# Cross-attention scores on four row tiles of 32, a new order of the batches' work, and the gathered rows of the last batch by a product with a selection matrix

**Profiler page.** How to read it: one execution, slowest core, us unless ns; L and a number is a source line. 1 busy time by engine, 2 the same in 40 slices (tenths; PEclk the granted TensorE clock), 3 DMA queues, 4 the chain that set the end, 5 groups by cost and what they waited for, 6 DMA issues and landing times.

```text
span 441.6 us, 8130 instructions
## 1 busy us (share of the span) xinstructions
PE 400.9 (91%) x2636; PEld 312.2 (71%) x2636; DVE 313.8 (71%) x709; ACT 177.4 (40%) x278; POOL 111.3 (25%) x169
## 2 busy tenths in 40 slices
PE   4799998999999999999999999999987985999970
PEld 3578666977887797789779778977864843645650
DVE  2852487479679967977896798789778833467783
ACT  1623245545635653462565356347413421221210
POOL 3023410103311130322023031302311436142225
PEclk9999998999999999999999999999998996899985
DMA  8900010002011201201020120100010103311000
GB/s 284 363 31 26 7 48 2 1 7 73 2 49 17 66 24 28 74 0 48 6 71 24 27 75 0 48 7 24 24 30 26 50 30 100 79 32 45 24 1 25
DMA packets 26192, 20.95 MB, mean 47 GB/s; under 512 B 13297, under 2 KB 22009, under 8 KB 26042
## 3 DMA queue, kind: packets, MB, share of 16 engines
q1 hardware_dynamic: 24872, 17.83, 13.5%
q0 software_dynamic: 576, 1.31, 1.2%
q10 hardware_dynamic: 722, 1.53, 1.0%
HBM read 13.48 MB, written 6.82 MB: 46 GB/s over the span
## 4 chain that ended last, share of the span: by engine, by line
PE 74%; DVE 10%; issue 8%; ACT 4%; DMA 2%; POOL 1%; DVEq 0%; SPq 0%; ACTq 0%; POOLq 0%
PE psum L368 51%; PE psum L1641 6%; PE psum L548 4%; PE psum L494 3%; DVE smax L969 3%; PE psum L1667 2%; PE psum L480 2%; ACT qk L773 1%; PE psum L507 1%; ACT phi L788 1%; DVE pr L1794 1%; DMA weights<-in_w_aq 1%; DMA pr<-x_rows,src_row 1%; PE psum L1479 1%; POOL out L1612 1%
## 5 line engine op out<-in xcount | busy, mean ns | idle before, releaser
L788 ACT ACTIVATE phi<-phi 128x1024 f32<-128x1024 f32 x32 | 33.8, 1055 | 32.3 <-DVE phi L960 32.3
L940 DVE TENSOR_REDUCE fmax<-psum 128x16 f32<-128x1024 f32 x32 | 38.9, 1215 | 9.4 <-PE psum L368 9.4
L368 PEld LDWEIGHTS psum<-vbd,prT 128*128 128x128 f32 x320 | 38.3, 191 | 3.7 <-issue 2.1
L1231 POOL TENSOR_SCALAR rs<-mv 128x2 f32<-128x2 f32 x24 | 4.6, 192 | 139.1 <-issue 95.8
L960 DVE TENSOR_TENSOR phi<-psum,shift 128x1024 f32<-128x1024 f32 x32 | 39.1, 1221 | 0.8
L368 PE MATMUL psum<-vbd,prT 128*128 128x68 f32 (+1 forms) x320 | 39.4, 275 | 0.0
L368 PE MATMUL psum<-xT,weights 128*128 128x256 f32 x128 | 32.4, 400 | 5.6 <-DMA weights<-in_w_aq 5.6
L368 PE MATMUL psum<-projbd,qk 64*128 64x256 f32 x256 | 34.4, 396 | 1.3 <-ACT qk L773 0.8
L1641 PE MATMUL psum<-sq,w 128*128 128x512 f32 x64 | 31.6, 639 | 0.7 <-ACT sq L1689 0.7
L368 PEld LDWEIGHTS psum<-xT,weights 128*128 128x128 f32 x128 | 25.1, 201 | 9.1 <-DMA weights<-in_w_aq 5.6
L773 ACT ACTIVATE prT<-psum 128x512 f32<-128x512 f32 x40 | 23.0, 601 | 21.3 <-PE psum L548 21.1
(11 more groups left out here) (187 smaller groups left out, 796.7 us busy)
## 6 DMA issues: line engine op xcount, KB each, us to landing
xT<-in_xT SPq DMA_DIRECT2D x8, 256.0 KB, 2.6
xrow<-in_x SPq DMA_DIRECT2D x8, 256.0 KB, 2.8
w<-in_w_units SPq DMA_DIRECT2D x8, 256.0 KB, 2.7
x_rows<-x SPq DMA_DIRECT2D x8, 256.0 KB, 2.3
y_rows<-y SPq DMA_DIRECT2D x8, 256.0 KB, 2.1
out<-x SPq DMA_DIRECT2D x8, 256.0 KB, 2.1
w_units<-in_w_units SPq DMA_DIRECT2D x1, 1024.0 KB
cst<-in_cst ACTq DMA_DIRECT2D x1, 845.0 KB, 7.1
```

The lines of the kernel that those rows point to most:

```text
L368: return nc.tensor.matmul(o, l, r, start=start, stop=stop)
L788: nc.scalar.activation(f, f, ACT.Exp).then_inc(f_exp, 1)
L940: nc.vector.tensor_reduce(fmax[:, u, :], f_banks[u][:].rearrange("p (h m) -> p h m", m=M), AX_X, ALU.max).then_inc(f_max, 1)
```

**Starting point.**

| | us |
|---|---|
| median of 3 runs (lowest, highest) | 442.88 (441.93, 445.28) |
| the profiled execution: its own time | 443.47 |
| its span in the trace | 441.6 |
| TensorE products busy (share) | 400.9 (91%) |
| VectorE busy (share) | 313.8 (71%) |
| ScalarE busy (share) | 177.4 (40%) |
| GpSimd busy (share) | 111.3 (25%) |

**Reference program.**

```
x = layernorm(x + favor_attention(x))
q, k = rope(x @ Wq.T + bq), rope(ctx @ Wk.T + bk)            # 16 heads of 16
x = layernorm(x + softmax(q @ k.T / 4) @ v @ Wo.T + bo)      # 77 keys a batch
shared = ln(silu(x @ sw1.T + sb1) * (x @ sw2.T + sb2)) @ sw3.T + sb3
x_moe = x[index_b, index_t]                                  # 512 rows
shared[index_b, index_t] = w0 * shared[index_b, index_t] + w1 * best_expert(x_moe)
out = layernorm(x + shared)
```

**Change tried.** The scores of one row tile become eight products on 32 rows each, against keys laid out for two heads; the heads of the cross-attention are renumbered to suit. The calls in the steps of all engines are put in another order, in which batch `a` goes through the whole first attention within its step, and the PSUM banks are dealt out anew. The rows of batches 0 to 6 are gathered early and multiplied with the identity into PSUM; the rows of the last batch are added to them by a product of `x2`, still on the chip, with a matrix of ones and zeros. A gather from memory of all 512 rows stays, for VectorE, and has its wait there.

```diff
@@ constants and head order
+def cross_head_at(c, j):
+    return 4 * (j // 2) + 2 * c + j % 2
...
@@ PSUM banks
-        pairs = [pb(f"psum_{2 * n}{2 * n + 1}", 1024) for n in range(4)]
-        f_banks, ft_banks = (pairs[1], pairs[3], pairs[1], pairs[0]), (pairs[3], pairs[0])
-        num_banks, oT_bank, wo_bank, x1T_bank = (bank(7), bank(4)), bank(2), bank(6), bank(0)
-        xq_bank, qT_bank, s_banks = bank(4), bank(6), (pairs[3], pairs[1], pairs[1], pairs[3])
+        psum = pb("psum", 8 * 512)
+        f_banks, ft_banks = (pair(1), pair(6), pair(3), pair(6)), (pair(3), pair(6))
+        num_banks, oT_bank, wo_bank, x1T_bank = (bank(5), bank(7)), bank(7), bank(3), bank(0)
+        xq_bank, qT_bank, s_banks = bank(0), bank(2), (pair(3), pair(1), pair(4), pair(1))
...
-        ktbd = sb("ktbd", [P, DC, 4, LK])
+        ktbd = sb("ktbd", [P, DC, 2, LK])
...
@@ tensor: scores
-            def scores(b, u):
-                t, c = u // 2, u % 2
-                if u == 0:
+            def scores(b, t):
+
+                if t == 0:
                     after(pe, qT_out, 1, b, 1)
                     after(pe, ktbd_s, 1, b, 1)
-                for s in range(2):
-                    last = mm(s_banks[u][:, 512 * s:512 * s + 4 * LK], qT[64 * s:64 * s + 64, c, t * P:(t + 1) * P],
-                              ktbd[64 * s:64 * s + 64, c, :, :])
+                for c in range(DC):
+                    for r in range(4):
+                        rows, o = slice(32 * r, 32 * r + 32), 512 * (r % 2) + 2 * LK * c
+                        last = mm(s_banks[2 * t + r // 2][:, o:o + 2 * LK], qT[rows, c, t * P:(t + 1) * P], ktbd[rows, c, :, :])
                 last.then_inc(s_mm, 1)
...
@@ tensor: step, the new order (for the old one see the listing above)
+                if A:
+                    if Cc and not third:
+                        after(pe, z1_s, 1, c - 1, 1)
+                    kq_proj(a, 0, k_bank, w["ak"], k_mm)
+                if Cc:
+                    if Bb:
+                        after(pe, y1_sum, 1, b, 1)
+                    probs_T(c, 3)
...
+                if A:
+                    if Cc and not third:
+                        after(pe, stz_s, TT, c - 1, TT)
...
+                    kq_proj(a, 1, q_bank, w["aq"], q_mm)
+                if Cc:
+                    if not Bb:
+                        pe.wait_ge(D_.ix, D_.same_ready)
+                    weigh_values(c, 0)
...
+                if Cc:
+                    weigh_values(c, 1)
+                if A:
+                    if Cc and not third:
+                        after(pe, y3_sum, TT, c - 1, TT)
...
+                    features(a, 0)
...
+                    norms_T(a)
+                if Bb:
+                    if A:
+                        after(pe, q_out, 2, a, 2)
+                    if not A:
+                        after(pe, stz_s, TT, c - 1, TT)
+                    after(pe, x1_s, TT, b, TT)
+                    transpose_rows(x1T_bank, x1).then_inc(x1T_mm, 1)
+                if Cc:
+                    after(pe, pt_out, GROUPS, c, 4)
+                    probs_T(c, 4)
...
+                if A:
+                    norms(a)
+                    if Cc:
+                        after(pe, o_b, 2, c, 1)
...
+                    features(a, 1)
+                if Bb:
+                    after(pe, x1T_out, 1, b, 1)
...
+                    rows_times(xq_bank, x1T, w["xq"]).then_inc(xq_mm, 1)
+                if Cc:
+                    if A:
+                        after(pe, f_sub, 4, a, 1)
+                    weigh_values(c, 2)
...
+                if A:
+                    if Cc:
+                        after(pe, pt_out, GROUPS, c, 5)
...
+                    features(a, 2)
+                if not A and not Bb:
+                    after(pe, pt_out, GROUPS, c, 5)
+                    D_.prep_pair(pe, 0)
+                if A:
+                    after(pe, n_out, 1, a, 1)
+                    values(a)
+                if Bb and not A:
+                    after(pe, o_b, 2, c, 1)
+                    D_.spread_targets(pe)
+                if Cc:
+                    weigh_values(c, 3)
+                if A:
+                    after(pe, f_sub, 4, a, 2)
+                    features(a, 3)
+                    kv(a, 0)
+                if Bb:
+                    if not A:
+                        after(pe, y3_sum, TT, c - 1, TT)
+                    queries_T(b)
+                if A:
+                    after(pe, f_sub, 4, a, 3)
+                    features_T(a, 0)
+                    kv(a, 1)
+                if Cc:
+                    if Bb:
+                        after(pe, rope_m, 3, b, 3)
+                    if not Bb:
+                        after(pe, stz_s, TT, c - 1, TT)
+                    after(pe, o_b, 2, c, 2)
+                    transpose_rows(obT_bank, ob).then_inc(obT_mm, 1)
...
+                if Bb:
+                    if A:
+                        after(pe, ft_out, 2, a, 1)
+                    if not Cc:
+                        pe.wait_ge(pre_act, 4)
+                    scores(b, 0)
...
+                if not A and not Bb:
+                    pe.wait_ge(D_.p_act, 1)
+                    D_.place_other_rows(pe)
+                if A:
+                    key_values_T(a)
+                if not A and not Bb:
+                    D_.prep_pair(pe, 1)
+                if Cc:
+                    after(pe, obT_out, 1, c, 1)
+                    rows_times(wx_bank, obT, w["xo"]).then_inc(wx_mm, 1)
...
+                if A:
+                    after(pe, f_sub, 4, a, 4)
+                    features_T(a, 1)
+                    numerators(a, 0)
+                if not A and not Bb:
+                    pe.wait_ge(D_.p_act, 2)
+                    D_.prep_constants(pe)
+                if A:
+                    numerators(a, 1)
+                if Bb:
+                    if Cc:
+                        after(pe, y2_sum, 1, c, 1)
+                    if not Cc:
+                        pe.wait_ge(pre_dve, 13)
+                    probs_T(b, 0)
+                if Cc:
+                    if not A:
+                        after(pe, z1_s, 1, c - 1, 1)
+                    after(pe, x2_s, TT, c, TT)
+                    transpose_rows(x2T_bank, x2).then_inc(x2T_mm, 1)
+                if Bb:
+                    after(pe, s_sub, 4, b, 1)
+                    if A:
+                        after(pe, o_a, 2, a, 1)
+                    after(pe, s_sub, 4, b, 2)
+                    scores(b, 1)
...
+                if not A and not Bb:
+                    D_.add_last_rows(pe, 0)
+                if A:
+                    after(pe, o_a, 2, a, 2)
+                    transpose_rows(oT_bank, oa).then_inc(oaT_mm, 1)
+                if not A and not Bb:
+                    D_.prep_pair(pe, 2)
+                if Cc:
+                    hidden(c)
+                if A:
+                    after(pe, oaT_out, 1, a, 1)
...
+                    rows_times(wo_bank, oaT, w["ao"]).then_inc(wo_mm, 1)
+                if not A and not Bb:
+                    D_.add_last_rows(pe, 1)
+                if Bb:
+                    after(pe, s_sub, 4, b, 3)
+                    probs_T(b, 1)
+                    after(pe, s_sub, 4, b, 4)
+                    probs_T(b, 2)
+                if not A and not Bb:
+                    D_.prep_pair(pe, 3)
+                if Cc:
+                    if Bb:
+                        after(pe, pt_out, GROUPS, b, 1)
+                    if not Bb:
+                        after(pe, y2_sum, 1, c, 1)
+                    gated_T(c)
+                    if not Bb:
+                        after(pe, y3_sum, TT, c - 1, TT)
+                    shared_out(c)
...
@@ vector: what stands between the two halves of the maxima (new order)
+                if Bb:
+                    s_maximum(b, 0)
+                    s_maximum(b, 1)
+                    s_subtract(b, 0)
...
                 if Cc:
                     sum_2(c)
...
                     after(dve, y2_sum, 1, c, 1)
                     stats(c, lambda t: y2[:, t, :], st2, mv2_s, st2_s, rs2_s)
                     aggregate(c, st2, mv2, st2_s, mv2_s)
                 if Bb:
+                    s_subtract(b, 1)
...
                 if A:
+                    norm_a(a, 0)
...
@@ stage_d
+    def pick_last(self, dve):
+        dve.wait_ge(self.spread, 1)
+        for t in range(TT):
+            self.nc.vector.tensor_scalar(self.picks[t], self.spread_bank, self.cst[:, C_ROW + t:C_ROW + t + 1], 1.0,
+                                         ALU.is_equal, ALU.mult).then_inc(self.picked_s, 1)
+    def gather_other_rows(self, pool):
+        gp = self.nc.gpsimd
+        pool.wait_ge(self.num_mm, 2 * B)
+        gp.memset(self.others, 0.0).then_inc(self.others_zero, 1)
+        pool.wait_ge(self.others_zero, 1)
+        pool.wait_ge(self.x2_stored, 16 * (B - 1))
+        pool.wait_ge(self.ix, self.gather_ready)
```

(229 more changed lines are left out.)

246 lines of the change are left out of this document (75 added, 171 removed).

**Estimate beforehand.** TensorE was taken to bound the batches; savings of 5 us (scores), 4 (last batch's path) and 3 (clock) sum to 12 us, with order and prologue at zero, giving 431 us, 8 in 10 between 421 and 443.

**Outcome.** The kernel now needs 2.5% less time.

| | before | after |
|---|---|---|
| median, us (lowest to highest) | 443.04 (441.93 to 445.28) | 432.18 (431.66 to 433.18) |
| ratio, 95% interval | | 0.9748 (0.9723 to 0.9772) |
| the profiled execution: its own time, span | 443.47, 441.6 | 432.14, 430.4 |
| TensorE products busy | 400.9 | 391.0 |
| VectorE busy | 313.8 | 308.8 |

The change made the kernel 2.5% faster; 431 us had been forecast. The page after, in 40 slices of 10.8 us: TensorE is at 9 tenths all through the loop (slices 11 to 28), and a dip of busy time and clock, deeper than before, stands in the drain (slices 30 to 33).

The account below looks back on a forecast made before the run.

Parts of the forecast that it names:

- TensorE bounds the loop: In the batches: TensorE busy 45.59 of 46.00 us, so product time saved per batch comes off eight times if TensorE stays fed.
- The scores: Products with the keys in each batch: from 3.2 us to 2.3 to 2.6, taken as 0.6 a batch, about 5 in all.
- the full halving: Scores' products in all batches: the larger saving of 13 us, which the forecast did not take.
- The new order and the prologue: Steps' order and prologue: put at zero; the first attention stands bare in the first step, but less is left to drain.
- The last batch's path: From the last x2's transposes to the first expert product: 13.5 us to 9.5, 4 saved, as gather and transposes leave it.
- the clock behind it: First expert's products after the old wait: 6.31 us instead of 3.43, at half clock; without the gap 3 us comes back.
- The strongest way to a slower kernel: Between the scores' halves: TensorE waits about 2 us a batch for VectorE, sixteen lost against twelve won, 449 us; slower 0.14.

**Why the forecast was right, and where its parts were not.**

The kernel was forecast at 431 us and took 432.18, against 443.04 before. The main cause of the gain is the overlap of the scores' products on four row tiles, in a loop that TensorE bounds: with the scores alone put back on two tiles of 64 the kernel took 441.54 us.

**TensorE bounds the loop, so product time comes off once a batch: right.** The loop's period fell from 39.10 to 37.33 us, and TensorE is busy 37.33 of it. With the same products on one, two and four row tiles a call took 2.36, 1.32 and 0.81 us, there are two calls a batch, and the periods of 40.43, 38.35 and 37.33 us differ by just twice the call. The kernel with two tiles of 64 and all else as changed ran beside a kernel before of 444.01 us, a ratio of 0.997; with the change it is 0.9748. Most of the gain hangs on the four tiles.

**The scores, put at 5 us: too small.** This is the step that failed. The forecast took 0.6 us a batch, from the reading that tiles overlap only in part (2.3 to 2.6 us a batch left), and turned down the full halving of 13 us. The scores went from 3.2 to 1.62 us a batch, 26.0 to 13.9 in all, nearly the halving. The rows before showed two tiles with 0.2 us a record, and this was read as a limit of overlap. It was not: with two tiles of 64 four records took 0.79 us (before) and eight records 1.31 (in the new order, with both halves of a row tile in one call), so four records more cost 0.52 us, 0.13 each, and every call has a fixed part of some 0.27. The old order paid that part four times a batch, the new one twice. The same two figures, 0.13 us for a group of 154-column records that run at once and 0.28 us a call, give 2.36, 1.32 and 0.80 us for one, two and four tiles, where 2.36, 1.32 and 0.81 were measured. So within the call the tiles overlap fully (an estimate from these lengths), and of the 12.1 us saved 4.1 come from fewer calls (21.9 us in all with two tiles of 64 in the new order) and the rest from the four tiles. The Trainium skill, "TensorE: Matmul & The Clock Gate", section "Part 3: Packing small matmuls — row/col tiling", gives 3.07 times the speed for four row tiles of 32 at 512 columns. Here the trace shows 2.36 / 0.81 = 2.9 times at 154 columns, which is near it.

**The new order and the prologue, put at zero: wrong by about 5 us the other way.** The three steps ahead of the loop became 1.7 us longer and the drain 3.2 us. In the drain before, TensorE was busy 42.6 of 47.3 us; after, 39.1 of 50.5. So work did move out of it, as the forecast said, but the drain did not shrink: with the new order and without the early rows' path it took 47.1 us, though TensorE was busy only 36.9 of them. One cause is plain in the traces. TensorE waits 3.98 us for the last batch's attention output (3.84 without the early rows' path; at most 0.8 for any such output in the drain before), because VectorE now does the search for doubled targets, 2.8 us, ahead of it and no longer behind it; the granted clock of the next 3.8 us is 0.59. What moving that search back would save was not run. The 3.4 us between 47.1 and 50.5 are the early rows' path: its product takes 3.02 us of TensorE, partly at the lower clock, and its ones and zeros take 1.41 us of VectorE ahead of the queries, for which TensorE waits 1.91 us, and not at all without them. What made the steps ahead of the loop longer was not tried.

In the loop the order matters too. Four tiles alone in the old order, with the calls where the later half had stood, made the kernel slower, 459.29 us: the products were as cheap, but TensorE waited 3.1 us a period, mostly for the features, the exponents and the gate. With two tiles of 64 the new order has a period of 38.33 us against 39.10, most of it (0.58) by fewer calls. So here the overlap paid only together with the new order; whether another place in the old one would do was not tried.

**The last batch's path, put at 4 us, and the clock behind it, put at 3 us: each about 1 us off, their sum right as long as the drain is left out.** From the last `x2` to the first expert product it took 13.6 us and takes 8.5, with TensorE busy throughout, so 5.1 us came off. Before, TensorE was busy half of that way (6.8 us) at a mean granted clock of 0.82, a mix of the two levels of 1.2 and 2.4 GHz, and the first expert's eight records took 6.31 us; now the clock of the way stays at 1.00 and they take 3.60. The experts' stretch fell by 2.2 us. With the path through memory put back alone the kernel took 438.04 us, ratio 0.9872: the path is worth 1.2% of the time, about 5.5 us, and not 7, since the drain pays some 3 us for the early rows.

**The strongest way to a slower kernel, TensorE waiting 2 us a batch for VectorE between the halves of the scores: it did not happen in the new order**, where TensorE is busy all of a period. Waits of that size, 3.1 us a period, came up when the four tiles were put into the old order, for the gate, the features and ScalarE's exponents above all.

That the total came out within 1.2 us is luck: a term that was too small by some 4 us in the loop met drain and prologue costs of 5 us that had been put at zero.

**What to carry to other kernels.**

Products that contract over few rows (32 here) overlapped across row tiles, and with the columns in all the same the time of a call followed the number of tiles in flight. Read it from the length of whole calls of two sizes: the mean of one record hides the overlap, and the time of a call divided by its records hides the part that each call costs anew. In a loop that one engine fills, its time comes off one to one, but here only in an order in which the results' readers keep pace: price the order with the change, not apart from it. Work moved off the last path into a drain was not free, and in a drain it pays to look at what an in-order engine does just ahead of the result that the next one waits for: here it was 2.8 us of work that could have come later.

**What the runs showed of the hardware.**

Sixteen records of 32 rows and 154 columns took 2.36 us on one row tile, 1.32 on two and 0.81 on four; eight records of 64 rows and 308 columns on two tiles took 1.31. So with the columns of all records the same, the number of tiles set the time.

Not expected: the order among the records hardly counted, 0.83 us with all four records of a tile in a row against 0.81 with the tiles in turn. In both traces the sixteen records start in four groups of four, at most 0.04 us apart within a group, and from the second group on 0.13 us from one group to the next; on one tile the records start one by one, from the second on 0.13 us apart. Four records of one tile can then hardly be such a group, so records of different tiles seem to start together though a tile's records stand in a row in the program. Which record belongs to which tile the trace does not tell, so how this comes about stays open.
